# Last output group in two half-width steps, convolutions in six parts

### What is the reference?

```python
# attention layer, window branch: wf is (b, 4 windows, 8 heads * 128)
wf = _merge(wf) @ Wout_w            # (.., 1024) @ (1024, 32*32*16)
wfeat = wfeat + wf                  # patch branch and window branch
x = wfeat.reshape(b, WN, WN, WS, WS, C).transpose(0, 5, 1, 3, 2, 4).reshape(b, C, SZ, SZ) + x
# residual block
out = relu(conv2d_same(x, w1, b1))  # 3x3, 16 -> 16 channels
out = conv2d_same(out, w2, b2)
return out + x
```

### Which lines change?

Groups 0 to 6 stay. The last group is made in two steps of 2 columns each. Each such step takes four loads of the same 640 KB, a load holding the 2 columns of two heads; the four matmuls of a load go to the same four places of the array, and these now hold (head parity, column). The transposition of such a step multiplies by two halves of the identity in turn into one accumulator, which also sums the two heads' halves. The convolutions run in six parts of 7, 8, 8, 4, 2 and 4 columns (first) and 6, 8, 8, 4, 2 and 6 or 4 columns (second) in place of eight and seven parts.

```diff
-CONV2_AT, TRANSPOSE_AT, CONV1_AT = 0, 1, 6
-LAST_CONV1_AT, LAST_CONV2_AT = 3, 6
+STEPS = [(GC * i, GC, i * H, H) for i in range(GROUPS - 1)]
+STEPS += [(WS - GC + GC // 2 * k, GC // 2, (GROUPS - 1) * H + H // 2 * k, H // 2) for k in range(2)]
+TRANSPOSE_AT = {1: 1, 2: 1, 3: 1, 4: 1, 5: 1, 6: 1, 7: 0, 8: 0}
+CONV1_AT = {(2, 3): 0, (4, 3): 1, (6, 3): 2, (7, 1): 3, (8, 1): 4}
+CONV2_AT = {(2, 7): 0, (4, 7): 1, (6, 7): 2, (7, 3): 3, (8, 2): 4}
...
+PART_AFTER = (1, 3, 5, 6, 7, 8)
+LAST, LAST_STEP = len(PART_AFTER) - 1, len(STEPS) - 1
+CONV1_PARTS = ((0, WS, 7, ((0, 7), (1, 7))), (7, WS, 8, ((0, 8), (0, 8))), (15, WS, 8, ((0, 8), (0, 8))),
+               (23, WS, 4, ((0, 4), (0, 4))), (27, WS, 2, ((0, 2), (0, 2))), (29, WS, 4, ((0, 4), (0, 3))))
+CONV2_PARTS = ((0, WS, 6, ((0, 6), (2, 6))), (6, WS, 8, ((0, 8), (0, 8))), (14, WS, 8, ((0, 8), (0, 8))),
+               (22, WS, 4, ((0, 4), (0, 4))), (26, WS, 2, ((0, 2), (0, 2))), (28, WS, 6, ((0, 6), (0, 4))))
...
-                sp.dma_start(out_ring[k][:, :], a["wout_w"][n]).then_inc(s_out_slot[k], 16)
+                first = (GROUPS - 1) * H
+                if n < first:
+                    sp.dma_start(out_ring[k][:, :], a["wout_w"][n]).then_inc(s_out_slot[k], 16)
+                else:
+                    half, pair = divmod(n - first, H // 2)
+                    src = a["wout_w"][first + 2 * pair:first + 2 * pair + 2, :, half * OSLOT // 2:(half + 1) * OSLOT // 2]
+                    sp.dma_start(out_ring[k][:, :].rearrange("p (h c) -> p h c", h=2), src.rearrange("h p c -> p h c")).then_inc(s_out_slot[k], 16)
...
                 for j in range(GC):
-                    ins = mm(banks[B_OW[i % 2]][WT * j:WT * j + WT, 0:OCOLS], wfT[:, (h % 2) * 4 + h // 2, :],
-                             w[:, OCOLS * j:OCOLS * j + OCOLS], start=h == 0, stop=h == H - 1)
+                    head = h * H // count + j // cols
+                    ins = mm(banks[B_OW[i % 2]][WT * j:WT * j + WT, 0:OCOLS], wfT[:, (head % 2) * 4 + head // 2, :],
+                             w[:, OCOLS * j:OCOLS * j + OCOLS], start=h == 0, stop=h == count - 1)
...
+                    w = wf_st[:, i % 2, k * P:k * P + rows]
+                    if n == P:
+                        ins = transpose(o, w, ident[:, :])
+                    else:
+                        for e in range(2):
+                            turned = ident[:, e * n:(e + 1) * n]
+                            if k < 2:
+                                turned = turned.rearrange("p (q b) -> p q b", b=BL)
+                            ins = mm(o, w, turned, start=e == 0, stop=e == 1)
```

More of the change, by code:

```diff
@@ L127, in pieces, with finished, rectified @@
     return [(col + h * stride + lo, stride, 1, hi - lo, h, lo) for h, (lo, hi) in enumerate((left, right))]
-def finished(i):
-    return sum(len(pieces(conv2_part(j))) for j in range(1, i + 1))
+def finished(p):
+    return sum(len(pieces(CONV2_PARTS[j])) for j in range(p + 1))
+def rectified(p):
+    return sum(len(pieces(CONV1_PARTS[j])) for j in range(p + 1))
 class Chain:
@@ L494, in window_norm, with store @@
             return tt(out=xv, in0=xv, in1=each(consts[:, WNB + 4 * s0:WNB + 4 * (s0 + ns)], WT), op=ALU.add)
-        def store(eng, i):
-            at = finished(i - 1)
-            for col, stride, wins, n, _, _ in pieces(conv2_part(i)):
+        def store(eng, p):
+            at = finished(p - 1)
+            for col, stride, wins, n, _, _ in pieces(CONV2_PARTS[p]):
                 at += 1
@@ L545, in _ @@
                 out_ring_load(n)
-            for i in range(1, GROUPS):
-                store(sp, i)
-            sp.wait_ge(s_st, 16 * finished(GROUPS - 1))
+            for p in range(LAST + 1):
+                store(sp, p)
+            sp.wait_ge(s_st, 16 * finished(LAST))
         @block.gpsimd
@@ L625, in _ @@
                 gp.memset(t[:, 1 + SZ:PADW, :], 0.0)
+                gp.memset(t[:, WS:WS + 2, :], 0.0)
             gp.memset(halo_z[:, :, :], 0.0)
@@ L882, in window_out_head @@
             def window_out_head(i, h):
-                n = i * H + h
+                _, cols, first, count = STEPS[i]
+                n = first + h
                 k = n % len(out_ring)
@@ L897, in window_out_transpose @@
                     pe.wait_ge(s_yb, i)
+                n = STEPS[i][1] * WT
                 for k in range(3):
@@ L900, in window_out_transpose, with conv1 @@
                     rows = min(P, OCOLS - k * P)
-                    o = banks[B_OT][0:rows, 2 * P:3 * P] if k == 2 else banks[B_OT][:, 0:2 * P].rearrange("p (q y b) -> p q y b", y=2, b=BL)[:, :, k, :]
-                    ins = transpose(o, wf_st[:, i % 2, k * P:k * P + rows], ident[:, :])
+                    o = banks[B_OT][0:rows, 2 * P:2 * P + n] if k == 2 else banks[B_OT][:, 0:2 * n].rearrange("p (q y b) -> p q y b", y=2, b=BL)[:, :, k, :]
+                    w = wf_st[:, i % 2, k * P:k * P + rows]
[7 more added lines that the diff above has]
+                            ins = mm(o, w, turned, start=e == 0, stop=e == 1)
                 ins.then_inc(s_oT, 1)
-            def conv1(i):
-                pe.wait_ge(s_y, i + 1)
+            def conv1(p):
+                pe.wait_ge(s_y, PART_AFTER[p] + 1)
                 own_rows, halo_rows = [(k, y_sb, k - 1) for k in range(3)], [(3, halo_y, -1), (4, halo_y, 1)]
[L910 to L913, removed]
+                if p > 0:
+                    pe.wait_ge(s_hza, p)
+                    pe.wait_ge(s_hzb, p)
+                at = whole(CONV1_PARTS[p])
                 n = at[3]
@@ L930, in conv1, with conv2 @@
                 here(own_rows)
-                pe.wait_ge(s_hyv, i + 1)
+                pe.wait_ge(s_hyv, PART_AFTER[p] + 1)
                 beside(halo_rows).then_inc(s_c1x, 1)
                 here(halo_rows).then_inc(s_c1, 1)
[L935 to L940, removed]
+            def conv2(p):
+                pe.wait_ge(s_z, rectified(p))
+                if p > 0:
+                    pe.wait_ge(s_fin, finished(p - 1))
+                at = whole(CONV2_PARTS[p])
                 o = banks[B_C2][:, 0:2 * at[3] * RB].rearrange("p (h k) -> p h k", h=2)
@@ L943, in conv2 @@
                     mm(o, toep[:, 1, kw, :], flat(columns(z_sb, *at, kw - 1)), start=kw == 0, stop=False)
-                pe.wait_ge(s_hzv, i + 1)
+                pe.wait_ge(s_hzv, p + 1)
                 mm(o, toep[0:96, 1, 3, :], flat(columns(halo_z, *at, 0, slice(0, 96))), start=False, stop=True).then_inc(s_c2, 1)
@@ L949, in conv2_last @@
                 col, stride, wins, n = piece[:4]
-                pe.wait_ge(s_z, GROUPS + k)
+                pe.wait_ge(s_z, rectified(LAST - 1) + k + 1)
                 if k == 0:
-                    pe.wait_ge(s_fin, finished(GROUPS - 2))
+                    pe.wait_ge(s_fin, finished(LAST - 1))
                 o = banks[B_C2_LAST[k]][:, 0:n * RB]
@@ L955, in conv2_last @@
                     mm(o, toep[:, 1, kw, :], flat(columns(z_sb, col, stride, wins, n, kw - 1)), start=kw == 0, stop=False)
-                pe.wait_ge(s_hzv, GROUPS)
+                pe.wait_ge(s_hzv, LAST + 1)
                 mm(o, toep[0:96, 1, 3, :], flat(columns(halo_z, col, stride, wins, n, 0, slice(0, 96))), start=False, stop=True).then_inc(s_c2, 1)
-            for i in range(GROUPS):
+            for i, (_, _, _, count) in enumerate(STEPS):
                 if i in AHEAD:
@@ L963, in _ @@
                     pe.wait_ge(s_wfT, 1)
-                for h in range(H):
+                for h in range(count):
                     window_out_head(i, h)
-                    if i > 2 and h == CONV2_AT:
-                        conv2(i - 2)
-                    if i > 0 and h == TRANSPOSE_AT:
+                    if TRANSPOSE_AT.get(i) == h:
                         window_out_transpose(i - 1)
-                    if i > 0 and h == (CONV1_AT if i < GROUPS - 1 else LAST_CONV1_AT):
-                        if i == 1:
+                    if (i, h) in CONV2_AT:
+                        conv2(CONV2_AT[i, h])
+                    if (i, h) in CONV1_AT:
+                        if CONV1_AT[i, h] == 0:
                             pe.wait_ge(s_tmain, 1)
@@ L975, in _ @@
                             pe.wait_ge(s_cpad, 1)
[L976 to L981, removed]
+                        conv1(CONV1_AT[i, h])
+            window_out_transpose(len(STEPS) - 1)
+            conv1(LAST)
+            for k, piece in enumerate(pieces(CONV2_PARTS[LAST])):
                 conv2_last(k, piece)
@@ L1169, in copy_out @@
             def copy_out(i):
-                act.wait_ge(s_used, PLACE["wout_w", i * H + H - 1] + 1)
+                act.wait_ge(s_used, PLACE["wout_w", STEPS[i][2] + STEPS[i][3] - 1] + 1)
                 if i >= 2:
@@ L1179, in halo_y_above, with relu @@
                 act.wait_ge(s_y, i + 1)
[L1180 to L1185, removed]
+                at = STEPS[i][:2]
```

(63 more changed lines are left out.)

### What did one profiled run look like?

The page is one execution under the profiler, slowest core; times in us unless marked ns, Lnnn a source line. Parts: engine busy times, 40 slices in busy tenths (PEclk is TensorE's granted clock), DMA queues, the critical chain, the costliest instruction groups (busy, mean ns, idle before and its releaser), DMA issues.

```text
span 438.1 us, 7939 instructions; the slowest of 8 cores (431.5 to 438.1 us)
## 1 busy us (share of the span) xinstructions
PE 402.5 (92%) x3234; PEld 280.8 (64%) x3234; DVE 229.6 (52%) x495; ACT 140.5 (32%) x394; POOL 42.9 (10%) x78
## 2 busy tenths in 40 slices
PE   2786899999999999999999979949799999999997
PEld 2663685775876776767766658629574854855554
DVE  3787828807709429249085373783527145245222
ACT  1538715307114122142141321520543143141111
POOL 7900000000000000000000000610304002002000
PEclk9988688888888888889999968866778888888889
DMA  7999999999999999999999999999999999999940
GB/s 186 335 346 327 319 337 327 340 322 312 337 339 339 311 333 343 342 312 328 337 342 316 336 333 342 311 341 325 335 334 325 344 334 330 313 338 331 331 153 21
DMA packets 36740, 138.06 MB, mean 315 GB/s; under 512 B 4032, under 2 KB 5984, under 8 KB 36192
## 3 DMA queue, kind: packets, MB, share of 16 engines
q1 hardware_dynamic: 36640, 137.54, 95.2%
q10 hardware_dynamic: 64, 0.02, 0.1%
HBM read 136.49 MB, written 1.05 MB: 314 GB/s over the span
## 4 chain that ended last, share of the span: by engine, by line
PE 73%; DMA 11%; DVE 8%; SPq 5%; ACT 2%; issue 1%; DVEq 0%; ACTq 0%
PE pb L707 27%; PE pb L767 12%; DMA ring<-in_w_k 9%; PE pb L878 8%; PE pb L890 7%; PE pb L926 5%; SPq L517 4%; DVE acc L1319 3%; PE pb L943 3%; DMA out_ring<-in_wout_w 2%; PE pb L758 2%; PE pb L738 2%; PE pb L920 1%; DVE out_p_lo L1343 1%; PE pb L902 1%
## 5 line engine op out<-in xcount | busy, mean ns | idle before, releaser
L767 PE MATMUL pb<-ring,xs 128*32 128x256 f32 x1024 | 73.8, 427 | 0.0
L1319 DVE SCALAR_TENSOR_TENSOR acc<-vT,consts,acc 128x528 f32<-128x528 f32 (+1 forms) x64 | 56.5, 883 | 1.7
L707 PE MATMUL pb<-fl_hi,w_hi 128*128 128x512 f32 (+1 forms) x176 | 47.4, 418 | 4.7 <-ACT fl_hi L1039 3.9
L1307 DVE TENSOR_REDUCE st<-pb 80x4 f32<-80x512 f32 x8 | 5.5, 687 | 84.5 <-PE pb L738 84.5
L767 PEld LDWEIGHTS pb<-ring,xs 128*32 128x32 f32 x1024 | 31.0, 118 | 26.6 <-issue 6.5
L890 PE MATMUL pb<-out_ring,wfT 128*32 128x320 f32 x512 | 47.3, 505 | 0.7 <-DMA out_ring<-in_wout_w 0.7
L707 PE MATMUL pb<-fl_hi,ring_lo 128*128 128x512 f32 (+1 forms) x192 | 46.8, 391 | 0.0
L707 PEld LDWEIGHTS pb<-fl_hi,w_hi 128*128 128x128 f32 x176 | 34.2, 216 | 18.7 <-issue 8.4
L707 PE MATMUL pb<-fl_lo,w_hi 128*128 128x512 f32 (+1 forms) x176 | 42.7, 390 | 1.4 <-DVE fl_lo L1291 1.4
L707 PEld LDWEIGHTS pb<-fl_hi,ring_lo 128*128 128x128 f32 x192 | 37.6, 210 | 5.8
L707 PEld LDWEIGHTS pb<-fl_lo,w_hi 128*128 128x128 f32 x176 | 34.1, 208 | 6.9 <-DVE fl_lo L1291 1.9
(11 more groups left out here) (206 smaller groups left out, 564.3 us busy)
## 6 DMA issues: line engine op xcount, KB each, us to landing
ring<-in_wv_w SPq DMA_DIRECT2D x128, 512.0 KB, 18.0
out_ring<-in_wout_w SPq DMA_DIRECT2D x64, 640.0 KB, 11.9
ring<-in_wqk_w SPq DMA_DIRECT2D x16, 512.0 KB, 16.9
ring<-in_w_k SPq DMA_DIRECT2D x8, 512.0 KB, 16.1
ring<-in_w_q SPq DMA_DIRECT2D x8, 512.0 KB, 15.4
ring<-in_w_v SPq DMA_DIRECT2D x8, 512.0 KB, 14.0
out_p<-in_wout_p SPq DMA_DIRECT2D x4, 1024.0 KB, 12.2
x_sb<-in_x SPq DMA_DIRECT2D x4, 512.0 KB, 8.4
```

The source lines that it names most:

```text
L707: ins = mm(o, w[:, f * D:f * D + D], t[:, f, :].rearrange("p (g t) -> p g t", t=GT)[:, :, tok], start=k == 0 and f == 0, stop=k == 2 and f ...
L767: ins = mm(banks[B_WV][WT * j:WT * j + WT, 0:256], xs[:, q % (2 * PER_HEAD), :], w[:, 256 * j:256 * j + 256], start=q == 0, stop=q == WVW - 1)
L1319: done(v.scalar_tensor_tensor(out=fo, in0=fi, scalar=consts[:, DWP + t:DWP + t + 1], in1=fo, op0=ALU.mult, op1=ALU.add))
```

### How long did it take before?

| | |
|---|---|
| time, median of 3 (lowest to highest) | 437.19 us (436.81 to 438.54) |
| the profiled execution's own time | 439.78 us |
| its span, slowest core (core 4) | 438.1 us |
| spans of the eight cores | 431.5 to 438.1 us |
| granted TensorE clock, cores 0 to 7 | 0.889, 0.893, 0.937, 0.941, 0.837, 0.835, 0.883, 0.879 |
| TensorE busy / DMA queue q1, core 4 | 92% / 95.2% |
| loads of `Wout_w` | 64 of 640 KB, 11.9 us from issue to landing |

### Did it help?

Change in run time: +0.67%.

The kernel became slower: 440.54 us, median of 6 runs (439.66 to 441.24), against 437.22 us for the kernel before on the same chip (436.81 to 438.54). The ratio is 1.0067, 95% interval 1.0046 to 1.0087. The forecast was 435.7 us. In part of the executions of the other kernels, the one before too, at least one pair of cores ran at a mean granted clock of 0.80 to 0.86 and ended some 4 us or more later; none of the changed kernel's six executions had such a core.

The account below looks back on a forecast made before the run. TensorE was taken to bound low-clock core 4 (+2.7 + 0.6 - 1.6 - 2.1 = -0.4 us), loads the others (2.1 us gained); a gain between, 1.5 us off 437.2, gave 435.7 us, range 434.2 to 437.3.

Parts of the forecast that it names:

- Two limits lie side by side: Before the last head: TensorE, at clock 0.81, bounds core 4; loads of the last matrix set the pace on core 0.
- The tail, forecast 2.1 us shorter: After the last load: conv1's matmuls save 0.95 us, neighbour matmuls 0.2, conv2 0.8, VectorE's adds 0.2; 2.1 us in all.
- The added transposition in the body: Ahead of the last load: one more transposition adds 0.55 us of work.
- The two columns' convolutions: Ahead of the last load: the columns taken from the tail come back at the lower clock, some 2.7 us on core 4.
- a core that waits for loads hides the body's part and keeps the 2.1 us: On cores waiting for loads: work added ahead of the last load costs nothing; the tail's 2.1 us or more is gained.
- Fewer parts save about 1.6 us: In the body: two fewer conv1 parts, one fewer of conv2 and fewer breaks between heads save about 1.6 us of start-ups.
- The strongest way to the other side: Last eight loads: halved rows move slower and the single head is too short, adding 3 to 4 us, ending at 439 us.
- a gain of 0.4 us: On core 4, the slowest, at low clock: +2.7 + 0.6 - 1.6 - 2.1 = -0.4 us.

### Why was the prediction wrong?

The main cause of the slowdown of 0.67%: the change put about 4.4 us more TensorE work ahead of the last load, and at the same time moved the work of 4 columns of both convolutions behind the last stretch in which TensorE still had idle time. On every core TensorE's last wait for a load ended between 393 and 400 us, and it was the bound from there to the end, the last load's sums were copied 3.4 us later (424.7 for 421.3 us), and the shorter tail gave back only 1.5 us. With the half-width steps alone the mean span was 433.9 us, with the wide parts alone 434.1, before 434.2, with both 436.7; with 2.6 us of matmuls left out ahead of the last load of the changed kernel it was 433.4.

The clock is a rival that the traces settle. In the changed kernel the wide parts leave TensorE without work earlier in the stage, and the granted clock falls there: on core 1 TensorE was busy for 5.65 us of 10 between 350 and 360 us, and the clock was 0.50 in the next 10 us, where the kernel before had 1.00 (and 0.83 in the 10 us behind these). With the wide parts alone it fell to 0.52 on the same core. The lines are busy PE, PEld, DVE, ACT, POOL, then clock, DMA share and GB/s; the first of the changed kernel, the second with the wide parts alone:

```profile
360.00:370.00 10.00, 7.04 (x47) 1.62 (x43) 1.77 (x7) 2.72 (x4) 1.65 (x4) 0.50 0.97 322
```

```profile
360.00:370.00 10.00, 7.16 (x60) 2.74 (x53) 4.84 (x13) 2.22 (x2) 2.96 (x6) 0.52 0.99 334
```

The kernel with the wide parts alone lost nothing, so the fall alone is not the cause. Nor does it explain the late last copy: from its last wait for a load to that copy the changed kernel took 28.2 us on the six cores with a clock of 1.00 throughout, and 29.6 and 29.8 us on cores 0 and 6, whose clock was lower for a part of it. In the mean of eight cores that is 0.4 us of the 3.4.

The points of the forecast, in its order:

- "Two limits lie side by side", TensorE on cores with a low clock and the loads on the others: right for the kernel before. On core 0 TensorE was busy for 16.48 us of 20 between 400 and 420 us, at full clock and with the DMA share at 0.97 or more.
- The tail, forecast 2.1 us shorter, got 1.5 us shorter. The convolutions and adds gave more than was said: the first went from 4.80 to 3.46 us (0.70 + 2.13 + 0.47 + 1.50 to 0.54 + 1.49 + 0.36 + 1.07), the second from about 3.3 to 2.5 us. The transposition took 0.9 us back, 1.47 us for 0.58, and stood nowhere in the tail's sum.
- The added transposition in the body was taken at 0.55 us, the price of the old one at the lower clock. It took 1.41 us at full clock, so this term was short by 0.9 us. The two columns' convolutions took 3.0 us at full clock, for which 2.7 us at the lower one was said. The old form leaves one record for each of three blocks; summing two halves by accumulating matmuls makes six matmuls of two records each. Each record loads the block's weights anew for 64 streamed elements: a load of 128 columns took 0.19 us, one of 64 columns 0.136 us, and the twelve records follow each other every 0.118 us, where the old three, of 128 streamed elements, followed every 0.16 us. The Trainium skill, "TensorE: Matmul & The Clock Gate", section "LDWEIGHTS (loading the stationary operand)", says that the time of a weight load goes with its columns and not its rows, P/1.2 ns, which gives 107 ns for 128 columns as an estimate; the trace agrees in kind (fewer columns, shorter load) and shows longer records. So there were four times as many records, each shorter by only a quarter. That the weight loads set their pace is likely by these durations, but no run shows it.
- The step that failed: "a core that waits for loads hides the body's part and keeps the 2.1 us". It holds only while the added work fits into the idle time that lies behind the point where the work can start. Ahead of the last load came 1.41 us of transposition, 1.95 us of a first convolution over 2 columns and 1.08 us of a second, 4.4 us in all, against 3.5 us of idle time between 400 and 420 us on core 0 of the kernel before. With the half-width steps alone, the parts all narrow, the last copy came 1.5 us later, and the gain of the tail was gone already.
- "Fewer parts save about 1.6 us": the saving is real but lies in the wrong place. A part of 8 columns took 5.9 + 3.6 us (first and second convolution) where two of 4 columns take 6.5 to 6.7 + 3.8, so 0.8 to 1.0 us less. For it, 4 columns of both convolutions (5.3 us) wait one group longer. What mattered was when TensorE time was spent: beside the half-width steps, a wide part in group 4 of the 8 (numbered from 0) changed nothing (433.8 us, and the kernel before beside it 433.8), the one in group 6 cost 3.3 us (437.3 against 433.9 with all parts narrow).
- The strongest way to the other side was said to be shorter rows and the single head between copy and transposition. With whole rows put back the mean span stayed at 436.7 us, and in the changed kernel the last transposition ahead of the last load started right behind the single head, without a wait (core 1). The time did end on that side, by another road.
- On a core with a low clock the forecast was a gain of 0.4 us. The changed kernel itself had no such core, so this stays untested. With the half-width steps alone, cores below a mean granted clock of 0.86 took 440.8 us against 438.2, a loss; but with the wide parts alone, which add no work, they took 440.4 us (6 spans only), so the loss is not shown to come from the added work.

What stays open: in one core of the changed kernel (core 1) the DMA share fell to 0.78 between 370 and 380 us, about 2 us of loads lost while TensorE worked through a wide part; the granted clock had been 0.50 in the 10 us before, but core 3, at 0.51 in the same 10 us, kept a DMA share of 0.99 behind them, so the clock alone does not explain it. And the profiled executions account for 1.9 of the 2.5 us; where the rest comes from, no trace shows.

### What carries over to other kernels?

Where transfers set the pace, the idle time of the computing engine is a stock with a place in time: count how much lies between the moment work becomes possible and the last transfer, and charge everything that is moved ahead of that transfer, or put off towards it, against the same stock. Two edits that are each free can overdraw it together. And price a rewritten operation by its records, not by the one that it replaces: here a transposition that also sums cost nearly three times the plain one (1.41 for 0.48 us).

### What was not expected of the hardware?

- A float32 transposition of 128 by 128 leaves one record for each block, at 0.16 us a block (three in 0.48 us, one of them 64 columns wide); the same block by an ordinary float32 matmul against half of the identity leaves two records, 0.24 us, for half of the output.
- Loads with rows of 2,560 bytes were no slower than with 5,120. On core 1 the eight half-row loads took 7.8 us from issue to landing in the median, and with whole rows put back the last seven loads took 8.0 us.
- A core pair's clock outweighs what was changed here (2.5 us): the same kernel before took 434.2 us on cores above a mean granted clock of 0.86 and 438.2 us on those below it.
